# Relative-position scores on their way through DRAM: whole rows of 8 KB at a pitch of 2049, one write per eight heads

## The chip, the cores and the metric

The kernel runs on all 8 cores of one Trainium2 chip. Each core works on two of the sixteen batch elements on its own; no core sends anything to another. The metric is device time in microseconds (us) of the slowest core.

## The reference, cut to what matters

The reference is a decoder of four layers on x of 16 x 128 x 128, each layer an attention, a cross-attention and a feed-forward part with a layer norm ahead of each. The change lies in the attention of the third layer (`_L2_attn_ref`), which adds relative-position scores to the content scores:

```python
rp = (r @ Wr.T).reshape(2 * Lq - 1, H, d_head).transpose(1, 0, 2)
AC = jnp.einsum('bhid,bhjd->bhij', q + u_bias[None, :, None, :], k)
BD = jnp.einsum('bhid,hjd->bhij', q + v_bias[None, :, None, :], rp)
BD = _rel_shift(BD)
attn = jax.nn.softmax((AC + BD) * scale, axis=-1)
out = jnp.einsum('bhij,bhjd->bhid', attn, v)
```

Lq is 128 and H is 16 heads of 8. BD has 255 columns for each query row i; `_rel_shift` takes for row i the 128 columns that begin at 127 - i. Row i is thus shifted by one column against row i - 1.

## The kernel before

Every core holds two batch elements, called lanes 0 and 1 here (a third, narrow lane works for another part of the decoder). All engines run programs that were put in order ahead of time: the table `ORDER` holds one digit per step and engine, and `interleave` takes the next step of the lane that the digit names. An engine goes through its list strictly in that order, and semaphores tie the engines together. TensorE's list (PE in the profile) also holds 110 filler matmuls (L1755), whose results nothing reads; each has a fixed place in the list. For SyncE (SP), which issues the DMAs, the string is "11211000001": lane 1's two writes, one row of other weights (`lifted_row`, L1708), lane 1's two reads, lane 0's two writes and two reads, and at the end the stores of the output (`keep`).

The third layer's attention goes like this in each lane u:

- PE makes the position scores in eight matmul steps (`position_scores`, L431), for four groups of four heads, each in an early and a late half of 128 columns. ScalarE (ACT, L1278) copies the early halves out of PSUM and counts `bd_ready`; VectorE (DVE, L912) copies the late halves and counts `bd_ready_late`. Heads 0 to 7 (plane 0) go to the tile `sx`, heads 8 to 15 (plane 1) to `pT`. Each tile is 128 rows (queries) of 8 heads x 256 columns, f32, so 8 KB a row.
- SP sends each plane to DRAM (`write`) and gets it back (`read`) shifted: DRAM rows are laid out at one pitch and read at a pitch that is one element less, so that row i begins one column further left than row i - 1. The result lands in `sx` (`dshift` is the same tile), 8 heads x 128 columns a plane.
- A row needs 128 of its 256 columns. Before, a plane is written as two DMAs of 64 rows each. The first half of the rows keeps columns 64 to 255, the second half columns 0 to 191 (`REL_KEPT`, 192), and DRAM holds them head by head at a pitch of 192. Each piece is 192 x 4 = 768 bytes. A read is also two DMAs, one per half of the rows, in pieces of 512 bytes.
- The read of plane 0 waits until all four writes of the lane have landed (`bd_out` and `bd_out_late`, 32 each); the read of plane 1 then follows with no wait.
- PE adds the shifted scores into PSUM by a matmul with the identity (`added_positions`, L448): for heads 0 to 7 after plane 0's two reads (`bd_back`), for heads 8 to 15 after plane 1's (`bd_back_late`). The content scores follow (L457), then the softmax on DVE (L904, L905) and ACT (L1284), and the product with the values (L484, L511).

The two waits of PE on the reads are these:

```python
if g == 0:
    self.wait(bd_back[u], 32)
if g == GROUPS // 2:
    self.wait(bd_back_late[u], 32)
self.take_bank(g, probs_ready[u], g + 1)
nc.tensor.matmul(bank(g), ident, dshift[u][:, g * 512:g * 512 + 512], start=True, stop=False)
```

Of the kernel before, what the change touches and what calls it, by code (L numbers as in the profile page):

```python
# [14 lines left out]
F32 = mybir.dt.float32  # L15
# [8 lines left out]
BATCH, SEQ, DIM = 16, 128, 128  # L24
HEADS = 16
# [5 lines left out]
PLANES = 2  # L31
REL = 256
REL_ROWS = SEQ // 2
REL_KEPT = 192
SLOT = 16
GROUPS, PER_GROUP = 4, HEADS // 4
HEAD_TOKENS = 8
# [59 lines left out]
def interleave(order, programs):  # L97

    for lane in order:
        next(programs[int(lane, 16)])  # L100
    for program in programs:
        for _ in program:
            pass
# [14 lines left out]
def decoder_program(nc, dram, cols, out):  # L118

    with ExitStack() as whole:  # L120
# [11 lines left out]
        def own_sems(name):  # L132
            return [sem(f"{name}{u}") for u in OWN_RANGE]
# [41 lines left out]
        bd_out = own_sems("bd_out")  # L175
        bd_out_late = own_sems("bd_out_late")
        bd_back = own_sems("bd_back")
        bd_back_late = own_sems("bd_back_late")
# [94 lines left out]
        position = [sx, pT]  # L273
# [25 lines left out]
        def batch_columns(u):  # L299

            return slice(u * DIM, (u + 1) * DIM)

        def by_head(t, n):
            return t.rearrange("p (h k) -> p h k", h=n)
# [1248 lines left out]
        def stage_matrices(i, n=1):  # L1553
            return stages[:, i * HIDDEN0:(i + n) * HIDDEN0]
# [21 lines left out]
        with nc.Block() as block:  # L1576
# [100 lines left out]
            @block.sync  # L1677
            def _(sp):
                own_columns = slice(0, OWN * DIM)

                def load_tokens(tile, name, s):
                    sp.dma_start(tile[:, own_columns].rearrange("s (b d) -> s b d", b=OWN),
                                 dram[name].rearrange("b s d -> s b d")).then_inc(s, 16)
                    sp.dma_start(tile[0:HEAD_TOKENS, batch_columns(HEAD_LANE)], dram["head_" + name]).then_inc(s, 16)

                def load_later(i):
                    at = slice(later_edges[i], later_edges[i + 1])
                    sp.dma_start(pack["later"][:, at], dram["later"][:, at]).then_inc(later_in[i], 16)

                load_tokens(x_all, "x", x_loaded)  # L1690
                sp.dma_start(pack["first"][:, :], dram["first"]).then_inc(loaded, 16)
                sp.dma_start(wide_in[:, :], dram["wide"]).then_inc(wide_loaded, 16)
                load_tokens(ctx_all, "ctx", ctx_loaded)
                for i, n in STAGES_OF.items():
                    sp.dma_start(stage_matrices(i, n), dram["stages"][:, i * HIDDEN0:(i + n) * HIDDEN0])\
                        .then_inc(stage_in[i], 16)
                    if i == INNER_STAGES:
                        sp.dma_start(bias_rest[:, :], dram["biases"]).then_inc(biases_in, 16)
                        sp.dma_start(mask_raw[:, :], dram["mask"]).then_inc(mask_in, 16)
                sp.dma_start(rel_in[:, :], dram["rel"]).then_inc(rel_loaded, 16)  # L1700
                load_later(1)
                load_later(0)
                load_later(2)

                def lifted_row():

                    sp.wait_ge(lift_ready, len(pieces))
                    sp.dma_start(pack["later"][0:1, 0:n_lifted], dram["lifted"]).then_inc(lifted_in, 16)  # L1708
                    yield

                seen = Seen()

                def write(u, p):
                    sp.wait_ge(bd_ready[u], seen.next(bd_ready[u], 2))
                    sp.wait_ge(bd_ready_late[u], seen.next(bd_ready_late[u], 2))
                    rows = by_head(position[p][u], HEADS // PLANES)
                    for half in range(2):
                        at = slice(half * REL_ROWS, half * REL_ROWS + REL_ROWS)
                        first = REL - REL_KEPT if half == 0 else 0
                        sp.dma_start(dram["shift"][u][p, half].rearrange("h (i c) -> i h c", c=REL_KEPT),  # L1720
                                     rows[at, :, first:first + REL_KEPT]).then_inc((bd_out, bd_out_late)[p][u], 16)

                def read(u, p):

                    if p == 0:
                        sp.wait_ge(bd_out[u], 32)
                        sp.wait_ge(bd_out_late[u], 32)
                    skew = REL_KEPT - 1
                    for half in range(2):
                        at = slice(half * REL_ROWS, half * REL_ROWS + REL_ROWS)  # L1730
                        src = dram["shift"][u][p, half][:, REL_ROWS - 1:REL_ROWS - 1 + REL_ROWS * skew]
                        sp.dma_start(by_head(dshift[u][at, p * HALF:p * HALF + HALF], HEADS // PLANES),
                                     src.rearrange("h (i c) -> i h c", c=skew)[:, :, 0:SEQ])\
                            .then_inc((bd_back, bd_back_late)[p][u], 16)

                def keep(u):
                    sp.wait_ge(x_done[u], 2)
                    sp.dma_start(out[u], x_all[:, batch_columns(u)]).then_inc(stored, 16)

                def lane(u):  # L1740
                    yield write(u, 0)
                    yield write(u, 1)
                    yield read(u, 0)
                    yield read(u, 1)
                    yield keep(u)

                interleave(ORDER["sync"], [lane(u) for u in OWN_RANGE] + [lifted_row()])
                sp.wait_ge(stored, 16 * OWN)
# [492 lines left out]
```

## Time and profile before

| What | us |
|---|---|
| median of 3 runs (lowest to highest) | 303.19 (301.33 to 317.33) |
| the profiled execution, its own time | 300.9 |
| its span on the slowest core (core 2) | 299.1 |
| spans of the eight cores | 295.8 to 299.1 |

The span runs from a core's first to its last instruction; the 1.8 us beside it lie around the program. All rows below are core 2's, in microseconds from the start of its span. PE's 1770 matmuls are busy for 249.5 us of the span, which is 83%; this count includes the fillers.

### The profile page before, as it was taken

The numbers are of one execution on the slowest core, as the hardware profiler recorded it, in microseconds if no ns is written. First come the engines' busy times: TensorE is split into PE (matmuls) and PEld (weight loads), VectorE is DVE, ScalarE is ACT, GpSimd is POOL, SyncE is SP. The second block draws the span as 40 slices with busy tenths as digits, with TensorE's granted clock in tenths as the row PEclk, the third lists the DMA queues.
The fourth block names the chain that finished last, engine by engine and source line by source line (L and its number), as shares of the span: only waits on it lengthen the run. The fifth ranks groups of instructions, "written<-read, shape, count | busy, mean of one in ns | idle before, by whom it ended". The sixth has DMA issues, their size and how long they took to land.

```text
span 299.1 us, 4562 instructions; the slowest of 8 cores (295.8 to 299.1 us)
## 1 busy us (share of the span) xinstructions
PE 249.5 (83%) x1770; PEld 173.8 (58%) x1770; DVE 170.0 (57%) x495; ACT 115.1 (38%) x246; POOL 50.3 (17%) x72
## 2 busy tenths in 40 slices
PE   6659899998899988999999997992831549899996
PEld 6347597675456654466446674561310138789996
DVE  2492578778356568811748777982652646543113
ACT  1113143348513142340214443330385997334230
POOL 4762020032210002010101112007035000100000
PEclk9787989999996999889999999998555556999999
DMA  6999950000000000269640000000000000000000
GB/s 184 308 346 339 334 208 5 0 1 3 0 1 2 0 2 0 45 173 256 143 88 2 1 2 0 2 1 0 0 0 1 2 0 0 2 0 2 0 2 18
DMA packets 11319, 18.52 MB, mean 62 GB/s; under 512 B 561, under 2 KB 9793, under 8 KB 10657
## 3 DMA queue, kind: packets, MB, share of 16 engines
q1 hardware_dynamic: 11298, 18.23, 20.7%
q8 instruction: 14, 0.23, 0.3%
q14 instruction: 7, 0.06, 0.1%
HBM read 14.95 MB, written 3.28 MB: 61 GB/s over the span
## 4 chain that ended last, share of the span: by engine, by line
PE 57%; DVE 18%; ACT 12%; POOL 5%; DMA 3%; issue 2%; SPq 1%; DVEq 0%; ACTq 0%
PE core L457 6%; PE own L1755 6%; PE core L466 5%; PE own L638 5%; PE core L626 5%; POOL hs L1518 4%; PE own L484 4%; DVE pT L905 4%; DVE hs L904 3%; DMA bias_rest<-in_biases 3%; PE core L431 3%; ACT L1492 3%; PE core L1768 3%; PE core L448 2%; PE core L1775 2%
## 5 line engine op out<-in xcount | busy, mean ns | idle before, releaser
L1755 PEld LDWEIGHTS own<-first 128*128 128x128 f32 x220 | 34.8, 220 | 15.1 <-issue 14.8
L1755 PE MATMUL own<-first 128*128 128x128 f32 x220 | 42.3, 318 | 0.0
L1512 POOL TENSOR_TENSOR rs<-mv,minus_half 128x1 f32<-128x1 f32 (+1 forms) x27 | 15.0, 557 | 155.9 <-DVE mv L842 155.9
L904 DVE TENSOR_REDUCE hs<-core 128x4 f32<-128x512 f32 (+1 forms) x44 | 27.9, 635 | 14.5 <-PE core L457 14.3
L466 PE MATMUL core<-first,pT 128*128 128x128 f32 x160 | 28.0, 312 | 5.8 <-DVE pT L905 5.8
L1284 ACT ACTIVATE sx<-core 128x512 f32<-128x512 f32 (+1 forms) x44 | 24.0, 560 | 20.4 <-PE core L466 19.0
L905 DVE TENSOR_TENSOR pT<-core,hs 128x512 f32<-128x512 f32 (+1 forms) x44 | 28.3, 644 | 1.2
L466 PEld LDWEIGHTS core<-first,pT 128*128 128x128 f32 x160 | 21.4, 162 | 11.2 <-DVE pT L905 9.8
L484 PE MATMUL own<-sx,v 128*32 128x128 f32 (+1 forms) x416 | 20.1, 281 | 5.4 <-DVE v L1096 5.4
L1239 ACT COPY xnT<-own 128x128 f32<-128x128 f32 (+1 forms) x24 | 6.2, 257 | 41.6 <-PE own L365 41.6
L1006 DVE SCALAR_TENSOR_TENSOR x_all<-own,gate,x_all 128x128 f32<-128x128 f32 x32 | 11.2, 349 | 18.5 <-PE own L638 17.7
L457 PE MATMUL core<-kX,qk 32*128 32x512 f32 (+1 forms) x88 | 21.5, 613 | 0.0
L484 PEld LDWEIGHTS own<-sx,v 128*32 128x32 f32 (+1 forms) x416 | 13.9, 113 | 12.7 <-DVE v L1096 7.4
L1525 POOL TENSOR_TENSOR kX<-qk,first 128x512 f32<-128x512 f32 x10 | 10.8, 1078 | 47.5 <-ACT qk L1251 43.4
L626 PE MATMUL core<-xnT,later 128*128 128x128 f32 x128 | 16.7, 276 | 0.0
L626 PEld LDWEIGHTS core<-xnT,later 128*128 128x128 f32 x128 | 15.4, 192 | 0.1
L848 DVE TENSOR_SCALAR xn<-x_all,mv,rs 128x128 f32<-128x128 f32 (+2 forms) x27 | 10.0, 369 | 7.8 <-POOL rs L1512 7.3
L679 PE MATMUL own<-first,pT 128*128 128x128 f32 x4 | 1.4, 448 | 14.8 <-DVE pT L1062 14.8
L1518 POOL TENSOR_TENSOR hs<-hs,minus_half 128x32 f32<-128x32 f32 x2 | 11.8, 5884 | 7.7 <-DVE hs L1044 7.7
L365 PE MATMUL own<-first,xn 128*128 128x128 f32 (+1 forms) x24 | 7.7, 322 | 5.9 <-DVE xn L848 4.0
L1492 ACT ACT_TABLE_LOAD x9 | 11.5, 1283 | 1.5 <-PEq L2227 0.7
L431 PE MATMUL core<-rel,qvT 32*128 32x512 f32 x32 | 11.3, 625 | 0.5 <-DVE sx L912 0.4
(266 smaller groups left out, 441.3 us busy)
## 6 DMA issues: line engine op xcount, KB each, us to landing
later<-in_later SPq DMA_DIRECT2D x1, 2404.5 KB, 21.4
later<-in_later SPq DMA_DIRECT2D x1, 2244.0 KB, 27.5
stages<-in_stages SPq DMA_DIRECT2D x2, 1024.0 KB, 13.4
later<-in_later SPq DMA_DIRECT2D x1, 2048.0 KB, 32.7
sx<-shift SPq DMA_DIRECT2D x8, 256.0 KB, 5.3
shift<-sx SPq DMA_DIRECT2D x4, 384.0 KB, 5.6
shift<-pT SPq DMA_DIRECT2D x4, 384.0 KB, 4.8
stages<-in_stages SPq DMA_DIRECT2D x2, 512.0 KB, 9.5
```

The costliest lines, as they stand in the source:

```text
L431: nc.tensor.matmul(bank(b), qvT[u][group_rows(g), later:later + SEQ], head_positions(later)[group_rows(g), :], start=True, stop=True)\
L457: nc.tensor.matmul(by_head(out, PER_GROUP), qk[u][group_rows(g), 0:n], masked_keys(u)[group_rows(g)], start=mask is None, stop=True).then_ ...
L466: last = nc.tensor.transpose(out, rows, ident)
L484: last = nc.tensor.matmul(own[u][rows:rows + 32, t * 128:t * 128 + n], v32[u][0:n, pair, 2 * b:2 * b + 2, :], sx[u][0:n, h * 128:h * 128 + ...
L626: last = nc.tensor.matmul(plane(bank(2 * u + e % 2), c), field("L3_ffn_W1")[:, a:a + 128], xnT[u][:, :], start=True, stop=True)
L904: yield from self.after(nc.vector.tensor_reduce(m, s, AX, ALU.max))
L905: nc.vector.tensor_tensor(group_heads(summed[u], g, n), s, per_head(m, n), ALU.subtract)\
L1284: nc.scalar.activation(group_heads(sx[u], g, n), group_heads(core, g, n), ACT.Exp, scale=HSCALE)\
L1492: nc.scalar.preload_act_table_set(name)
L1512: nc.gpsimd.tensor_tensor(rs[u][0:n, 1:2], mv[u][0:n, 1:2], minus_half[0:n, :], ALU.pow).then_inc(rstd_ready[u], 1)
L1518: nc.gpsimd.tensor_tensor(hs[u][:, 2 * HEADS:4 * HEADS], hs[u][:, 0:2 * HEADS], minus_half[:, :].to_broadcast([SEQ, 2 * HEADS]), ALU.pow). ...
L1755: nc.tensor.matmul(filler_out[:, 0:128], ident, ident, start=True, stop=True)
```

## The change

Each plane is written by one DMA of all 128 rows, with all 256 columns of its 8 heads, so 8192 bytes a row. DRAM holds row after row at a pitch of 2049 elements (8196 bytes) and no longer head by head. The read steps through it at 2048 elements a row, so that a row again begins one column further left than the one ahead of it; it is still two DMAs of 64 rows in pieces of 512 bytes. The read of plane 0 waits for plane 0's write alone, the read of plane 1 for plane 1's.

```diff
-REL_KEPT = 192
+REL_PITCH = 2049
...
                 def write(u, p):
                     sp.wait_ge(bd_ready[u], seen.next(bd_ready[u], 2))
                     sp.wait_ge(bd_ready_late[u], seen.next(bd_ready_late[u], 2))
-                    rows = by_head(position[p][u], HEADS // PLANES)
+                    rows = dram["shift"][u][p].rearrange("(i c) -> i c", c=REL_PITCH)
+                    sp.dma_start(rows[:, 0:REL_PITCH - 1], position[p][u][:, :]).then_inc((bd_out, bd_out_late)[p][u], 16)
+
+                def read(u, p):
+
+                    sp.wait_ge((bd_out, bd_out_late)[p][u], 16)
+                    skew = REL_PITCH - 1
+                    src = dram["shift"][u][p, SEQ - 1:SEQ - 1 + SEQ * skew].rearrange("(i h c) -> i h c", i=SEQ, c=REL)
                     for half in range(2):
                         at = slice(half * REL_ROWS, half * REL_ROWS + REL_ROWS)
-                        first = REL - REL_KEPT if half == 0 else 0
-                        sp.dma_start(dram["shift"][u][p, half].rearrange("h (i c) -> i h c", c=REL_KEPT),
-                                     rows[at, :, first:first + REL_KEPT]).then_inc((bd_out, bd_out_late)[p][u], 16)
-
-                def read(u, p):
-
-                    if p == 0:
-                        sp.wait_ge(bd_out[u], 32)
-                        sp.wait_ge(bd_out_late[u], 32)
-                    skew = REL_KEPT - 1
-                    for half in range(2):
-                        at = slice(half * REL_ROWS, half * REL_ROWS + REL_ROWS)
-                        src = dram["shift"][u][p, half][:, REL_ROWS - 1:REL_ROWS - 1 + REL_ROWS * skew]
                         sp.dma_start(by_head(dshift[u][at, p * HALF:p * HALF + HALF], HEADS // PLANES),
-                                     src.rearrange("h (i c) -> i h c", c=skew)[:, :, 0:SEQ])\
-                            .then_inc((bd_back, bd_back_late)[p][u], 16)
+                                     src[at, :, 0:SEQ]).then_inc((bd_back, bd_back_late)[p][u], 16)
...
-    dram["shift"] = [nc.dram_tensor(f"shift_{u}", (PLANES, 2, HEADS // PLANES, REL_ROWS * REL_KEPT), F32,
-                                     kind="Internal").ap()
+    dram["shift"] = [nc.dram_tensor(f"shift_{u}", (PLANES, SEQ * REL_PITCH), F32, kind="Internal").ap()
```

Only SP's list of instructions changes. This is what it holds for lanes 1 and 0 before, from the first write to the last read; the number at a semaphore's end is the lane, and a wait stands at the row ahead of which it is made:

```order
L1720 DMA shift<-sx 64x8x192 [waits bd_ready_late1,bd_ready1]
L1720 DMA shift<-sx 64x8x192
L1720 DMA shift<-pT 64x8x192 [waits bd_ready_late1,bd_ready1]
L1720 DMA shift<-pT 64x8x192
L1708 DMA later<-in_lifted 1x4488 [waits lift_ready]
L1732 DMA sx<-shift 64x8x128 [waits bd_out_late1,bd_out1]
L1732 DMA sx<-shift 64x8x128 x3
L1720 DMA shift<-sx 64x8x192 [waits bd_ready_late0,bd_ready0]
L1720 DMA shift<-sx 64x8x192
L1720 DMA shift<-pT 64x8x192 [waits bd_ready_late0,bd_ready0]
L1720 DMA shift<-pT 64x8x192
L1732 DMA sx<-shift 64x8x128 [waits bd_out_late0,bd_out0]
```

And this is the same stretch of SP's list in the changed kernel:

```order
L1717 DMA shift<-sx 128x2048 [waits bd_ready_late1,bd_ready1]
L1717 DMA shift<-pT 128x2048 [waits bd_ready_late1,bd_ready1]
L1708 DMA later<-in_lifted 1x4488 [waits lift_ready]
L1726 DMA sx<-shift 64x8x128 [waits bd_out1]
L1726 DMA sx<-shift 64x8x128
L1726 DMA sx<-shift 64x8x128 [waits bd_out_late1]
L1726 DMA sx<-shift 64x8x128
L1717 DMA shift<-sx 128x2048 [waits bd_ready_late0,bd_ready0]
L1717 DMA shift<-pT 128x2048 [waits bd_ready_late0,bd_ready0]
L1726 DMA sx<-shift 64x8x128 [waits bd_out0]
L1726 DMA sx<-shift 64x8x128
L1726 DMA sx<-shift 64x8x128 [waits bd_out_late0]
```

Four write instructions a lane have become two, and the one wait ahead of four reads has become a wait ahead of each pair of reads. The order of planes, lanes and the lifted row is as it was.

## Rows read from the trace of the kernel before

**Rows 1.** The page's first line: the span and the instructions.
```profile
span 299.1 us, 4562 instructions; the slowest of 8 cores (295.8 to 299.1 us)
```

**Rows 2.** The chain of waits, 136 to 156 us: start, length, what.
```profile
138.19 1.05 PE core L431 x2
139.24 1.31 PE own L1755 x10
140.55 1.72 PE core L448 x4
...
143.78 1.91 PE core L448 x4
...
151.59 0.38 ACT sx L1289
...
152.02 0.44 PE own L511 x2
152.46 1.89 PE core L448 x4
...
155.40 0.63 PE core L448
```

**Rows 3.** L448 asked by source: the idle time of its engine ahead of it, times.
```profile
  issue: 3.4, 10
```

**Rows 4.** The timeline of SP, 100 to 165 us: start, length, what.
```profile
123.93 1.34 SPq L1720 DMA_DIRECT2D shift<-sx  x2
126.69 2.13 SPq L1720 DMA_DIRECT2D shift<-pT  x2
128.86 0.66 SPq L1708 DMA_DIRECT2D later<-in_lifted  x1
132.82 2.63 SPq L1732 DMA_DIRECT2D sx<-shift  x4
135.55 1.27 SPq L1720 DMA_DIRECT2D shift<-sx  x2
140.04 1.25 SPq L1720 DMA_DIRECT2D shift<-pT  x2
145.66 2.63 SPq L1732 DMA_DIRECT2D sx<-shift  x4
```

**Rows 5.** SP's waits, 100 to 165 us: in total, times, longest.
```profile
SPq L1727 <- DMA shift<-pT: 7.5, 2, 4.3
```

**Rows 6.** Lane 1's DMAs, a window each (123.5, 124.9, 128.3, 135.0): us to landing last.
```profile
shift<-sx SPq DMA_DIRECT2D x1, 384.0 KB, 4.1
...
shift<-sx SPq DMA_DIRECT2D x1, 384.0 KB, 5.1
...
shift<-pT SPq DMA_DIRECT2D x1, 384.0 KB, 5.5
...
sx<-shift SPq DMA_DIRECT2D x1, 256.0 KB, 5.6
```

**Rows 7.** Lane 0's DMAs, likewise (windows at 141.0, 146.5 and 148.0).
```profile
shift<-pT SPq DMA_DIRECT2D x1, 384.0 KB, 4.9
...
sx<-shift SPq DMA_DIRECT2D x1, 256.0 KB, 6.0
...
sx<-shift SPq DMA_DIRECT2D x1, 256.0 KB, 6.6
```

**Rows 8.** VectorE's timeline, 131 to 141 us: the copies that release lane 0's writes.
```profile
133.74 0.69 DVE L912 COPY sx<-core 128x512 f32<-128x512 f32 x1 [0.17 <-PE core L431]
...
139.28 0.69 DVE L912 COPY pT<-core 128x512 f32<-128x512 f32 x1 [3.81 <-PE core L431]
```

**Rows 9.** Three stretches with this traffic; the last columns are clock, DMA share, GB/s.
```profile
126.00:129.00 3.00, 3.00 (x16) 2.86 (x15) 0.88 (x3) 0.54 (x2) 0.09 (x1) 0.52 0.88 212
140.00:142.00 2.00, 2.00 (x9) 1.16 (x9) 0.00 (x0) 0.00 (x0) 0.00 (x0) 1.00 1.05 338
150.00:152.00 2.00, 1.97 (x37) 1.42 (x34) 0.00 (x0) 0.97 (x2) 0.00 (x0) 1.00 1.10 215
```

## The prediction

> **What bounds the kernel now.** I began with the page's first line, a span of 299.1 us on the slowest core [rows 1], and went on to the chain of waits around the round trip through DRAM. There PE follows itself from 138.19 to past 146 us without a gap: position scores, ten filler instructions, and at 140.55 the first added positions of lane 1 (L448), at 143.78 the second [rows 2]. The reader is to see that no DMA stands ahead of either. For lane 0 the chain runs over ACT's copy of lane 1's values (151.59, 0.38 long) and lane 1's L511 (152.02 + 0.44 = 152.46) straight into L448 at 152.46; the second one begins at 155.40 [rows 2]. Four instants thus matter: the reads have to be home at 140.55 and 143.78 (lane 1), 152.46 and 155.40 (lane 0). L448's engine was idle 3.4 us ahead of it in ten gaps, all put down to issue and none to a transfer [rows 3]. Earlier reads let PE do nothing sooner, since its order is fixed and fillers fill the time.
>
> Then I asked SP's side: when the writes go out, when the reads do, and what SP waits for [rows 4], which is plane 1's writes, 7.5 us in two waits, 4.3 the longest [rows 5]. So the wait that the change shortens is real on SP. How near its end comes to PE's four instants is read from the landings. Lane 1's last read goes out at 132.82 + 3 x 0.66 = 134.8 (four issues in 2.63 us) [rows 4] and lands 5.6 later [rows 6], at 140.4: 3.4 us ahead of 143.78. Lane 0's second read goes out at 145.66 + 0.66 = 146.3 [rows 4] and lands after 6.0 us [rows 7], at 152.3, some 0.1 us ahead of need. Its fourth goes out at 147.6 and lands after 6.6 [rows 4, 7], at 154.2: 1.2 us ahead. Lane 0 is on time, but barely; a later landing costs at once.
>
> **The change part by part.** First, issues. Two write instructions fall away per lane, four in all, at about 0.65 us of SP each (1.34 / 2 and 1.27 / 2) [rows 4]: 2.6 us of SP's time, none on the chain, worth 0. One of them ends earlier what stands ahead of the lifted row (L1708), which goes out 1.5 us sooner, at about 127.3; I find no one waiting for it here, so 0.
>
> Second, the writes themselves. Bytes per lane grow from 4 x 384 KB to 2 x 1024 KB, a third more, in pieces of 8 KB in place of 768 bytes. No row of before has such a write, so I bound it. The two stretches in which the traffic is writes alone moved 212 and 338 GB/s [rows 9]; 1024 KB is 1.05 MB, so the transfer T takes 3.1 us at the one and 4.95 at the other. What lies around a transfer: a 384 KB write that went out alone landed after 4.1 us [rows 6], of which 0.39 MB at those rates are 1.2 or 1.9, leaving 2.9 or 2.2. One whole write then lands 6.0 to 7.1 us after its issue. For comparison, the pair of halves that it replaces landed 0.67 + 5.1 = 5.8 us after the first issue [rows 4, 6]. I take 338 GB/s and 6.0 us: the 212 come from a stretch that holds the traffic's start, with the DMAs at 0.88 of their time, the 338 from one in which they are full at 1.05 [rows 9].
>
> Third, the waits. I follow the DMAs as if each had to let the one ahead pass.
> Lane 1: plane 0's write goes out at 123.93 as now, since the copies release it, and lands at 129.9. Plane 1's goes out at 126.69 [rows 4] and lands a T later than that, at 133.0 (its two halves now: 127.3 + 5.5 = 132.8 [rows 4, 6]). Plane 0's reads go out at 129.9, 2.9 us sooner, but their bytes stand behind plane 1's write; 0.52 MB at the 215 GB/s of reads [rows 9] is 2.4 us, so they land near 135.4, needed at 140.55. Plane 1's go out at 133.0 and 133.65, and with the 6.0 us of lane 0's second read [rows 7], the dearer neighbour, land by 139.65, needed at 143.78. Nothing of lane 1 is late.
> Lane 0: the copy that releases plane 0's write ends at 133.74 + 0.69 = 134.43 [rows 8]. SP, held by lane 1's reads until 135.55 now [rows 4], is free at 134.3, so this write leaves 1.1 us sooner; behind lane 1's reads it lands by 139.65 + 3.1 = 142.75. Plane 1's write is released at 139.28 + 0.69 = 139.97 [rows 8], as now, goes out at 140.04 [rows 4] and lands at 146.0 (now 140.7 + 4.9 = 145.6 [rows 4, 7]). Plane 0's reads no longer wait for that: they go out at 142.8, and land behind plane 1's write at 148.4, 4.1 us ahead of 152.46. Plane 1's go out at 146.0 and 146.65 (now 147.0 and 147.6) and land by 152.65, 2.7 us ahead of 155.40.
>
> What stands behind the new waits on SP: lane 0's writes behind lane 1's second wait, with 0.1 us to spare (134.3 against 134.43); the output stores, over a hundred microseconds later.
>
> The sum: issues 0, writes 0, waits 0, PE's order unmoved; 300.9 + 0 = 300.9 us, the profiled execution's own time. The other ends: below, all of the 3.4 us of idle time ahead of L448 [rows 3] could in truth be transfers, which would give 297.5. Above, with T = 4.95: lane 1's plane 1 lands at 136.0, its reads by 142.7, 1.1 us before need; lane 0's writes queue behind them to 147.6 and 152.6, and its last read lands at 152.6 + 0.65 + 6.0 = 159.3, 3.9 us too late: 304.8. Every 0.1 us of T adds 0.4 there, since four writes stand in a row.
>
> **A rule to weigh.** The writes of before start at multiples of 768 bytes, those of after at multiples of 8196, and the 512-byte reads, off such boundaries in both kernels, ran at 215 GB/s [rows 9]. The Trainium skill (DMA: Bandwidth & Descriptors, section Bandwidth) says that a descriptor which doesn't start at a 256-byte boundary begins its transactions at the boundary below, and pays for the unused bytes. For rows of 8 KB that is about one transaction more in 33, an estimate by that page; T would grow by some 3%, and the sum would stay at 300.9. No row here shows a write of that kind, so I keep the case below and give it less than I would without the rule.
>
> **The rivals.**
> (A) The rows off the grid are written at half of 338 GB/s, 169: T is 6.2 us, and the four writes in a row make lane 0's last read late by 3.9 + 4 x 1.25 = 8.9 us; PE stands at its second L448 and nothing gives that back: 309.8. It decides from T = 5.5 us, or 191 GB/s. For it: bytes grow by a third, and 212 GB/s is not far above [rows 9]. Against it: 338 GB/s in pieces ten times smaller. 11%.
> (B) The reads suffer. Rows that are read side by side now begin exactly 8192 bytes apart, where they were 764 apart. The Trainium skill (DMA: Bandwidth & Descriptors, section Latency and other measured facts) tells of copies that fell from 207 to 103 GB/s as the row pitch went from 512 KiB to 4 MiB, and calls the mechanism inferred. No run here shows it, and 8 KB lies far below. At half of 215 GB/s a pair of reads takes 4.9 us and not 2.4; lane 1's pair, lane 0's two pairs each add 2.4, 7.2 in all, less the 2.7 to spare: 4.5 late, 305.4. 7%.
> (C) The reads hold PE in the gaps that the view calls issue: 297.5 [rows 3]. For it: lane 0's second read lands 0.1 us ahead of need [rows 2, 7]. Against it: nine other gaps of the same kind. 8%.
> (D) The change doesn't do what it says, as plane 0's reads stand behind plane 1's write in the queues and land no sooner than if they had waited. This costs nothing either way, and is in the sum already.
>
> **How the numbers follow.** The forecast, no change that can be told, 70%, with its slow end at 304.8 in it; A 11%; B 7%; C 8%; a gain by something that I don't see 4%. A measurement of this kernel tells about 2% from no change, 6 us. B and C lie within that: same 0.70 + 0.07 + 0.08 = 0.85, slower 0.11, faster 0.04. The profiled execution is 0.4 us below the lowest of the three runs shown and 2.3 below their median of 303.19; I predict 300.9 + 0.6 = 301.5, between it and them. The range goes from C, 297.5 + 0.6 = 298, to 308, over the slow end and B and partly towards A.
>
> **What would show it.** Right: SP issues lane 0's plane-0 reads near 143 us, one write lands after some 6 us, no wait of PE on sx<-shift, and L448 still begins right behind L511. Wrong: a write of 1024 KB that needs over 8 us, lane 0's plane-1 reads going out after 149, or DMA named ahead of L448.

## The result, and the profile after

The changed kernel takes 308.24 us (median of 4 runs, 305.64 to 310.09), the kernel before on the same chip 302.38. The ratio is 1.0147, with a 95% interval of 1.0089 to 1.0206: slower by 1.5%, and the interval does not reach 1, where 301.5 us and no change had been predicted. The ratio, like all ratios below, compares the executions in the faster of two states that the chip shows, while the medians are over all. The profiled execution takes 305.64 us, 4.7 more than that of before.

The page of the changed kernel shows the slowest core (core 3) and, in its last part, the DMAs: issues, KB each, us to landing.

```profile
span 303.8 us, 4556 instructions; the slowest of 8 cores (296.8 to 303.8 us)
...
PE 52%; DVE 17%; ACT 12%; DMA 9%; POOL 5%; issue 2%; SPq 2%; DVEq 0%; ACTq 0%
...
shift<-sx SPq DMA_DIRECT2D x2, 1024.0 KB, 10.1
shift<-pT SPq DMA_DIRECT2D x2, 1024.0 KB, 10.4
sx<-shift SPq DMA_DIRECT2D x8, 256.0 KB, 5.2
```

DMA now stands for 9% of the chain of waits (3% on the page of before). A write lands after 10 us, where 6.0 to 7.1 had been worked out; a read lands as ever (5.3 before). The four writes one by one (the landings from a window each, at 122.5, 125.5, 136.1 and 138.9 us):

```profile
shift<-sx SPq DMA_DIRECT2D x1, 1024.0 KB, 8.7
...
shift<-pT SPq DMA_DIRECT2D x1, 1024.0 KB, 9.2
...
shift<-sx SPq DMA_DIRECT2D x1, 1024.0 KB, 11.5
...
shift<-pT SPq DMA_DIRECT2D x1, 1024.0 KB, 11.7
```

SP's timeline shows what follows, against [rows 4]:

```profile
125.52 0.33 SPq L1717 DMA_DIRECT2D shift<-pT  x1
...
131.43 4.47 SPq L1726 DMA_DIRECT2D sx<-shift  x4
136.00 0.55 SPq L1717 DMA_DIRECT2D shift<-sx  x1
138.83 0.33 SPq L1717 DMA_DIRECT2D shift<-pT  x1
147.53 4.18 SPq L1726 DMA_DIRECT2D sx<-shift  x4
```

Lane 0's reads begin to go out at 147.53, 11.5 us after plane 0's write, and in front of them SP waits for that write alone. In the kernel before all four went out from 145.66 on (core 2). PE's weight loads at lane 0's L448, with the idle time ahead of each and its releaser, show the price; in [rows 2] no transfer stood ahead of L448:

```profile
150.80 0.20 PEld L511 LDWEIGHTS own<-first,sx 128*128 128x128 f32 x2 [0.24 <-ACT sx L1289]
153.82 0.30 PEld L448 LDWEIGHTS core<-sx,first 128*128 128x128 f32 x2 [2.81 <-DMA sx<-shift]
...
156.46 0.50 PEld L457 LDWEIGHTS core<-kX,qk 32*128 32x128 f32 x4 [1.48 <-issue]
158.46 0.50 PEld L448 LDWEIGHTS core<-sx,first 128*128 128x128 f32 x2 [1.50 <-issue]
```

PE stands 2.8 us for lane 0's first reads. That is not all: from the first load of L448 to that of the second group it then takes 158.46 - 153.82 = 4.64 us, where it took 155.33 - 152.36 = 2.97 on core 2 before, and a load of 0.30 becomes one of 0.50. The stretches of core 3 tell why (in order: length, PE, PEld, DVE, ACT and POOL busy, granted clock, DMA share, GB/s):

```profile
123.00:125.00 2.00, 2.00 (x9) 1.15 (x7) 1.49 (x5) 0.58 (x1) 0.55 (x1) 0.81 0.82 307
125.00:129.00 4.00, 3.91 (x23) 3.68 (x23) 0.70 (x2) 1.33 (x5) 1.04 (x1) 0.67 0.99 166
139.00:141.00 2.00, 2.00 (x9) 1.04 (x8) 0.00 (x0) 0.00 (x0) 0.00 (x0) 1.00 1.07 357
141.00:145.00 4.00, 4.00 (x17) 1.59 (x15) 2.34 (x4) 0.00 (x0) 0.00 (x0) 1.00 1.00 182
...
152.00:155.00 3.00, 1.18 (x3) 0.68 (x4) 1.03 (x4) 0.00 (x0) 0.55 (x1) 0.99 1.15 192
155.00:157.00 2.00, 2.00 (x4) 0.50 (x4) 0.00 (x0) 0.00 (x0) 0.00 (x0) 0.50 0.08 12
157.00:161.00 4.00, 4.00 (x7) 1.17 (x4) 2.37 (x4) 0.00 (x0) 0.00 (x0) 0.50 0.00 0
```

The same core in the kernel before ran at full clock there:

```profile
155.00:161.00 6.00, 6.00 (x42) 3.81 (x41) 5.07 (x8) 2.94 (x8) 1.04 (x1) 1.00 0.01 3
```

After PE has stood still, its granted clock falls from 1.00 to 0.50, so from 2.4 to 1.2 GHz, until 161 us. Wait and clock together cost this core more than the wait alone. The same table shows the writes themselves. Lane 1's, with no read beside them, flow at 307 GB/s at first and then at 166; around lane 0's, where the tail of lane 1's reads is still in the first stretch, it is 357 and then 182, with the DMAs full at 1.00 of their time. Before, a stretch of writes ran at 338 [rows 9].

### The profile page after: what moved, and what is told of

Same layout as the page of the kernel before. It is cut to its first block, busy times and chain, and to the rows that moved or that the text cites. A ratio compares the mean times of both kernels' runs of the same rounds, so it can differ in the third digit from the quotient of the medians.

```text
span 303.8 us, 4556 instructions; the slowest of 8 cores (296.8 to 303.8 us)
## 1 busy us (share of the span) xinstructions
PE 251.3 (83%) x1770; PEld 172.1 (57%) x1770; DVE 168.6 (55%) x495; ACT 115.1 (38%) x246; POOL 50.2 (17%) x72
## 4 chain that ended last, share of the span: by engine, by line
PE 52%; DVE 17%; ACT 12%; DMA 9%; POOL 5%; issue 2%; SPq 2%; DVEq 0%; ACTq 0%
PE core L457 6%; PE own L638 5%; PE own L1748 5%; PE core L626 4%; PE core L466 4%; POOL hs L1518 4%; DMA shift<-sx 4%; DVE pT L905 3%; DVE hs L904 3%; PE own L484 3%; DMA bias_rest<-in_biases 3%; ACT L1492 3%; PE core L1761 2%; PE core L431 2%; PE core L448 2%
## 5 line engine op out<-in xcount | busy, mean ns | idle before, releaser
L1748 PEld LDWEIGHTS own<-first 128*128 128x128 f32 x220 | 33.9, 215 | 15.2 <-issue 14.9
L1748 PE MATMUL own<-first 128*128 128x128 f32 x220 | 41.4, 312 | 0.0
L466 PE MATMUL core<-first,pT 128*128 128x128 f32 x160 | 26.6, 301 | 4.8 <-DVE pT L905 4.8
L466 PEld LDWEIGHTS core<-first,pT 128*128 128x128 f32 x160 | 20.4, 156 | 10.3 <-DVE pT L905 9.2
L457 PE MATMUL core<-kX,qk 32*128 32x512 f32 (+1 forms) x88 | 23.6, 685 | 0.0
L1006 DVE SCALAR_TENSOR_TENSOR x_all<-own,gate,x_all 128x128 f32<-128x128 f32 x32 | 11.2, 349 | 18.5 <-PE own L638 17.7
L448 PE MATMUL core<-sx,first 128*128 128x512 f32 x16 | 10.2, 770 | 2.6 <-DMA sx<-shift 2.6
L1492 ACT ACT_TABLE_LOAD x9 | 11.5, 1283 | 1.5 <-PEq L2220 0.7
## 6 DMA issues: line engine op xcount, KB each, us to landing
shift<-sx SPq DMA_DIRECT2D x2, 1024.0 KB, 10.1
stages<-in_stages SPq DMA_DIRECT2D x2, 512.0 KB, 10.1
```

The lines of the kernel that those rows point to most:

```text
L457: nc.tensor.matmul(by_head(out, PER_GROUP), qk[u][group_rows(g), 0:n], masked_keys(u)[group_rows(g)], start=mask is None, stop=True).then_ ...
L466: last = nc.tensor.transpose(out, rows, ident)
L1492: nc.scalar.preload_act_table_set(name)
L1748: nc.tensor.matmul(filler_out[:, 0:128], ident, ident, start=True, stop=True)
```

## The experiments

Theory G was that rows which begin off a 256-byte grid are written slowly (the rival A of the prediction). It stood against the third more bytes or pieces of 8 KB as such (S in the expectations), reads at a pitch of 8192 bytes (R), and reads that disturb writes (W). G fell in the second set, and theory N took its place: two neighbouring rows that share a small unit of memory.

### First set: one part of the change at a time

Pitch 2112 and pitch 2051 differ from the changed kernel in the pitch. A row keeps its 2048 columns, and the read's view is written with the new pitch:

```diff
-REL_PITCH = 2049
+REL_PITCH = 2112
...
-                    sp.dma_start(rows[:, 0:REL_PITCH - 1], position[p][u][:, :]).then_inc((bd_out, bd_out_late)[p][u], 16)
+                    sp.dma_start(rows[:, 0:HEADS // PLANES * REL], position[p][u][:, :]).then_inc((bd_out, bd_out_late)[p][u], 16)
...
-                    src = dram["shift"][u][p, SEQ - 1:SEQ - 1 + SEQ * skew].rearrange("(i h c) -> i h c", i=SEQ, c=REL)
+                    src = dram["shift"][u][p, SEQ - 1:SEQ - 1 + SEQ * skew].rearrange("(i c) -> i c", c=skew)
+                    src = by_head(src[:, 0:HEADS // PLANES * REL], HEADS // PLANES)
```

> The changed kernel with a pitch of 2112 elements (8448 bytes, a multiple of 256) in place of 2049; the reads step by 2111. Bytes, pieces of 8 KB, order and waits are those of the changed kernel. Theory G (rows that begin off a 256-byte grid are written slowly): the four writes of 1024 KB land after about 6 us in place of 10.1 to 10.4, PE never waits for sx<-shift, time about 302. Rival S (the 8 KB piece itself, or the third more bytes): writes still land after 10 us, time about 307 to 308. Rival R (reads at a pitch of 8192 bytes): writes stay at 10 us, the reads get quicker than the 5.2 us median.

Measured: 303.15 us, ratio 0.9983 (0.9949 to 1.0017). The whole loss is gone with the same bytes, pieces and waits. The DMAs of the slowest core:

```profile
shift<-sx SPq DMA_DIRECT2D x2, 1024.0 KB, 4.4
shift<-pT SPq DMA_DIRECT2D x2, 1024.0 KB, 5.1
```

So neither the bytes nor the 8 KB piece cost any time here: such a write lands sooner than the 6.0 us that I had taken as its quick end.

> The changed kernel with a pitch of 2051 (8204 bytes, off the grid as 2049 is); the reads step by 2050 elements, so 8200 bytes and no power of two. Theory G: as the changed kernel, writes land after about 10 us, time about 307 to 308. Rival R (the reads' pitch of 8192 bytes is what costs): reads land sooner than 5.2 us and the time falls to 304 or less. Rival S: as the changed kernel.

Measured: 313.47 us, ratio 1.0298 (1.0233 to 1.0362), slower still than pitch 2049 and above the 307 to 308 expected. The writes of the profiled execution (316.64 us) land after 9.8 and 17.7 us on its slowest core. The reads' pitch is no power of two here, so it isn't that (rival R, B in the prediction).

Waits alone, in the kernel before:

```diff
-                    if p == 0:
-                        sp.wait_ge(bd_out[u], 32)
-                        sp.wait_ge(bd_out_late[u], 32)
+                    sp.wait_ge((bd_out, bd_out_late)[p][u], 32)
```

> The kernel before with the change's waits alone: each pair of reads waits for its own plane's two writes of 384 KB. Theory G and rival S, which put the whole loss on the writes: time as before, 301 to 303, lane 0's last read home 1 to 3 us sooner than 154.2 or about equal. Rival W (reads that go out while the next plane's write is in flight slow that write): plane 1's writes of 384 KB land after more than 5.5 us, and the time is 304 or more.

Measured: 303.04 us, ratio 0.9995 (0.9962 to 1.0027); the writes land after 4.6 and 4.8 us. Rival W is out, and the part of the change that lies in the waits is worth nothing by itself.

Bytes alone, in the kernel before (the read's start moves by 64 columns in the first half to match):

```diff
-REL_KEPT = 192
+REL_KEPT = 256
...
-                        src = dram["shift"][u][p, half][:, REL_ROWS - 1:REL_ROWS - 1 + REL_ROWS * skew]
+                        begin = SEQ - 1 - half * REL_ROWS
+                        src = dram["shift"][u][p, half][:, begin:begin + REL_ROWS * skew]
```

> The kernel before with all 256 columns kept: as many bytes as in the changed kernel (4 writes of 512 KB a lane and not 384), in pieces of 1024 bytes, head by head, on the 256-byte grid, with the waits of before. Theory G: the bytes alone are cheap, a pair of halves lands 6.5 to 7 us after its first issue, lane 0's last read some 1 to 2 us later than before, time 302 to 304. Rival B (a third more bytes is what the memory does not take): pairs land after 10 us or so, time 307 or more.

Measured: 306.44 us, ratio 1.0103 (1.0060 to 1.0146), between the two expectations; both missed. The DMAs of the slowest core show halves of 512 KB that land after 6.7 and 7.1 us:

```profile
shift<-sx SPq DMA_DIRECT2D x4, 512.0 KB, 6.7
shift<-pT SPq DMA_DIRECT2D x4, 512.0 KB, 7.1
```

Its waits show what came of it (us in total, times, longest):

```profile
PEld core L448 <- DMA sx<-shift: 2.2, 1, 2.2
```

A third more bytes in pieces of 1 KB, sent as halves, is thus not free. In pieces of 8 KB, sent as one write at a good pitch, it is.

### Second set: the grid, or something else

The kernel with pitch 2112 was changed in one thing each: before's waits; pitch 2064; pitch 2056; and a start 4 bytes later for every row (`[p, 1:1 + SEQ * REL_PITCH]` for the write, the read one element later too).

> Pitch 2112 with the waits of before: plane 0's reads wait for both planes' writes. Theory G with a part for the waits: writes still land after 5 to 6 us, but all four reads go out only when the later write is home, at some 145.5, so lane 0's last read lands about 2 us later than with pitch 2112 alone and some cores wait 1 to 2 us at L448 as with 256 columns kept (306.4); time 304 to 306. Rival N (the waits are worth nothing once the writes are quick): 303, as with pitch 2112 alone (303.15).

Measured: 303.11 us, ratio 1.0009 (0.9974 to 1.0043). My expectation missed and its rival held: with quick writes and all fillers in place, it doesn't matter which wait is used.

> Pitch 2064: 8256 bytes, a multiple of 64 and not of 256. If what costs is a row that begins inside a 64-byte unit, the writes land after 5 to 6.5 us as at pitch 2112, time 302 to 304. If every row has to begin on the 256-byte grid, they land after 9 to 10.5 us, time 306 or more.

> Pitch 2056: 8224 bytes, a multiple of 32 and not of 64. If the unit is 32 bytes or less, the writes land after 5 to 6.5 us, time 302 to 304; if it is 64 bytes or more, every second row or more is off, and they land after 8 us or more, time 305 or more.

Measured, one execution each: 302.06 and 300.68 us, beside 302.77 of before; on the slowest core the writes land after 5.4 and 4.4 us at pitch 2064, 4.4 and 5.0 at 2056. Rows need not begin at a multiple of 256 bytes, nor of 64.

> Pitch 2112, but every row begins 4 bytes behind the 256-byte grid, the reads likewise one element later. Theory G: the writes are slow again, 9 us or more, time 306 or more, though pitch and bytes are those of the quick kernel. Rival P (it is the pitch that counts, rows a little over 8192 bytes apart, and not where a row begins): the writes land after 5 to 6.5 us, time 302 to 304.

Measured: 300.39 us, and theory G falls. Every row begins off every grid, and the time is no longer for it, in one execution. On the slowest core, which has the quickest writes of the eight here, they land so:

```profile
shift<-sx SPq DMA_DIRECT2D x2, 1024.0 KB, 5.2
shift<-pT SPq DMA_DIRECT2D x2, 1024.0 KB, 5.8
```

Over the eight cores a write takes 6.5 us in the mean, against 5.4 at pitch 2112 on the grid and 9.2 in the changed kernel: slower than on the grid, and far from the loss.

What remained: at 2049 and 2051 the gap between one row's end and the next row's start is 4 or 12 bytes, so that the two share some unit of memory; or the start that moves from row to row.

### Third set: sharing, or a start that moves

> Pitch 2113: row i begins 4 x i bytes behind the grid as at 2049, but 260 bytes lie between the end of one row and the start of the next, where at 2049 there are 4. Theory N (two neighbouring rows that share a unit of memory, written by two DMA engines or at two times, hold each other up): writes as with the constant offset of 4 bytes, landing after 5.5 to 8 us, time 301 to 304. Rival V (rows whose start changes from row to row against the grid): as the changed kernel, writes land after 9 us or more, pieces of 8 KB take some 480 ns in the mean, time 306 or more.

Measured: 303.06 us, ratio 0.9996 (0.9965 to 1.0027). The starts move by 4 bytes a row exactly as at 2049, and nothing is lost once 260 bytes lie between rows:

```profile
shift<-sx SPq DMA_DIRECT2D x2, 1024.0 KB, 5.3
shift<-pT SPq DMA_DIRECT2D x2, 1024.0 KB, 5.5
```

> The changed kernel, pitch 2049, with the waits of before: plane 0's reads wait for both planes' writes. If the slow writes are slow by themselves: they land after 9 to 10.5 us as in the changed kernel, lane 0's reads all go out near 148, its plane 0 comes home later than in the changed kernel and the time is 308 to 311. If reads that run beside the writes make these slow (rival W again, for long writes): the writes land after 8 us or less and the time falls to 305 or less.

Measured: 313.46 us (307.29 to 316.53) against 303.15 of before, above the 308 to 311 expected. The four runs lie 9 us apart, so I read only that it isn't quick. The writes of the profiled execution land after 11.0 and 12.1 us on the slowest core, before any of a lane's reads go out: reads of the same lane beside the writes are not what makes these slow, and the late wait doesn't help.

The last kernels of this question put the rows end to end, at pitch 2048, and move all of them together by 0, 4, 16 or 32 bytes. Where rows abut, the offset alone says whether two rows meet inside a unit:

```diff
-REL_PITCH = 2049
+REL_PITCH = 2048
...
-                    rows = dram["shift"][u][p].rearrange("(i c) -> i c", c=REL_PITCH)
+                    rows = dram["shift"][u][p, 1:1 + SEQ * REL_PITCH].rearrange("(i c) -> i c", c=REL_PITCH)
...
+                    whole = dram["shift"][u][p, 1 + SEQ - 1:]
+                    src = bass.AP(whole.tensor, whole.offset, [[skew, SEQ], [REL, HEADS // PLANES], [1, SEQ]])
```

> Pitch 2048: rows begin on the 256-byte grid and abut, with no byte between them; the reads step by 2047. Theory N (two rows that share a unit of memory): no unit is shared, the writes land after 4 to 6.5 us, time 301 to 304. Rival D (what costs is that rows lie close together, so that the next row's first bytes follow the last row's end at once): slow as the changed kernel, 8 us or more, 306 or more.

Measured: 303.00 us, ratio 0.9977 (0.9939 to 1.0015). The DMAs of its slowest core:

```profile
shift<-sx SPq DMA_DIRECT2D x2, 1024.0 KB, 5.1
shift<-pT SPq DMA_DIRECT2D x2, 1024.0 KB, 4.6
```

> Pitch 2048 with every row 4 bytes behind the grid: rows abut in the midst of a unit, and all have the same start against the grid. Theory N: each inner boundary is a unit that two rows share, so the writes are slow, landing after 8 to 11 us, time 306 or more. Rival V (only starts that change from row to row cost): as with the constant offset at pitch 2112, 5.5 to 8 us, 301 to 304.

Measured: 311.89 us, ratio 1.0286 (1.0207 to 1.0365). The DMAs of its slowest core:

```profile
shift<-sx SPq DMA_DIRECT2D x2, 1024.0 KB, 9.2
shift<-pT SPq DMA_DIRECT2D x2, 1024.0 KB, 10.7
```

And PE's wait there, from the view of waits:

```profile
PEld core L448 <- DMA sx<-shift: 3.5, 1, 3.5
```

Four bytes of offset about double the landing and cost 3%, with no change in bytes, pitch, pieces, order or waits. At pitch 2112 the same four bytes cost nothing.

> Pitch 2048 with every row 16 bytes behind the grid. Theory N with a unit of 32 bytes or more: slow, the writes land after 8 us or more. With a unit of 16 bytes or less: 4 to 6.5 us.

> Pitch 2048 with every row 32 bytes behind the grid. Theory N with a unit of 64 bytes or more: slow, the writes land after 8 us or more. With a unit of 32 bytes: 4 to 6.5 us.

Measured, one execution each beside 303.62 of before: 306.01 us at 16 bytes, with writes that land after 10.1 and 12.5 us on the slowest core; 303.31 us at 32 bytes, with 4.6 and 5.4. Rows may meet at a multiple of 32 bytes and not in the midst of 32. The unit is 32 bytes, as far as one execution each shows it; the landings of these two lie far apart on the eight cores too (9.7 and 5.5 us in the mean). No kernel here has rows that end off the 32-byte grid and lie more than 12 but less than 256 bytes apart; that closeness without a shared unit is harmless is thus shown for rows on that grid alone.

### Fourth set: what the change was good for

With a good pitch the round trip is shorter than before, and the time is the same, as PE's fillers take the same room. So 18 of the 110 fillers were taken out (`FILLERS` 92, and the digit 8 at these places of the order), 16 of them between lane 0's first position score and lane 1's first added positions, two behind these. The computation is otherwise whole.

> Pitch 2064 with each plane's own wait, and 18 of PE's 110 fillers taken out: those between lane 0's position scores and lane 1's added positions, 4.2 us of the chain before; no computed value changes. If the round trip is no longer what sets the time there: lane 0's plane-1 write goes out 2 to 3 us sooner, its reads come home before PE needs them, and the time falls by 2 to 4 us against before, 299 to 301. Rival: PE waits at L448 for the reads or for copies what it saved, or its granted clock falls without the fillers: 302 to 304.

> The kernel before with the same 18 fillers taken out, its writes and waits as they were. If before's round trip is as long as the fillers hide: PE waits at lane 0's L448 for sx<-shift for 1 to 3 us of the 4.2 saved, time 301 to 303. Rival: as quick as the one with pitch 2064, 299 to 301, so that own waits and whole rows are worth nothing even then.

Measured: at pitch 2064 297.21 us, ratio 0.9780 (0.9726 to 0.9833), the quickest of all and below the 299 to 301 expected; with before's writes and waits 302.17, ratio 0.9967 (0.9933 to 1.0000). PE's longest waits at L448 on the slowest core of each, pitch 2064 first, and below them the same for before's writes:

```profile
PEld core L448 <- DMA sx<-shift: 1.6, 1, 1.6
```

```profile
PEld core L448 <- DMA sx<-shift: 4.6, 1, 4.6
```

The waits are those of lane 1's first L448. The kernel before gives back there what the fillers had taken, on all eight cores (2.5 to 6.8 us); the one at pitch 2064 waits longer than 0.9 us on this core alone. Which part of the change does this?

> The kernel before (halves of 64 rows, 192 columns) with each plane's own wait and the 18 fillers taken out. If the wait is the part of the change that is worth something: lane 1's reads go out some 3 us sooner, hardly any core waits at L448, and the time comes near the 297.2 of pitch 2064 with fewer fillers: 296 to 299. If whole rows are that part: cores wait at L448 for 2 us or more as with before's waits, 301 to 303.

> Pitch 2064, whole rows, with the waits of before and the 18 fillers taken out. If the own waits are what pays: reads of lane 1 go out 3 us later, PE waits at L448 on most cores, 300 to 302. If whole rows at a pitch that shares no unit are what pays: 296 to 299.

Measured: own waits alone 300.10 us, ratio 0.9889 (0.9846 to 0.9931); whole rows alone 302.05, ratio 0.9940 (0.9895 to 0.9984). The expectations named one part as the payer, and both were too simple. With fewer fillers the ratios, each to the kernel before on its own chip, are 0.9967 with neither, 0.9940 with whole rows, 0.9889 with own waits, 0.9780 with both. Whole rows alone can't be told from neither by the time, as the intervals overlap; both together gain clearly more than either. The traces show the path. Counted from the issue of lane 1's first write, its first reads go out after 8.9 us with neither, 7.2 with whole rows, 6.0 with own waits and 4.2 with both, and the idle time ahead of lane 1's first L448 is 3.9, 2.8, 2.3 and 0.9 us (means of the eight cores).

## Why the prediction was wrong

- **The step that failed is the second, the writes themselves.** It gave T as 3.1 to 4.95 us and a landing of 6.0 to 7.1. It is 8.7 to 11.7 on the slowest core. The upper bound came from two stretches of before [rows 9] whose pieces, at multiples of 768 bytes, share no 32-byte unit; those of pitch 2049 do. The bounds described bytes, and the cost lay at the rows' ends. The pieces of before lie end to end too, but they meet on the 32-byte grid: no write of before has two pieces in one unit, and the prediction should have said so.
- **The rule.** By the Trainium skill (DMA: Bandwidth & Descriptors, section Bandwidth), a descriptor that starts off the 256-byte grid begins at the boundary below and pays for the unused bytes. The prediction worked out an estimate of some 3% of T from it, and lowered rival A for it. Where rows share nothing, the time bears that out: pitch 2113 and the offset of 4 bytes at pitch 2112 cost none, though the landing grows by more than the estimate, from 5.4 us to 5.8 and 6.5 (means of the eight cores, one execution each). But the case here was another, and the rule was no reason against a slow write. A different rule has the same number: the Trainium skill (Collectives: The Full Stack, section Rules for kernel authors) asks for the buffers of collectives to be aligned to 32 bytes, to prevent a read-modify-write. The runs agree on the 32 bytes where two rows meet, and not that a start off them costs time by itself (offset of 4 bytes at pitch 2112); that a read-modify-write stands behind it, they don't show.
- **Rival A** had the rate nearly right (169 GB/s against 182 in the stretch), and its 309.8 us lies nearest to the 308.24 measured. That is in part luck: its loss of 8.9 us is too large beside 308.24 - 302.38 = 5.9, or the 1.5% of the ratio. Its cause, rows off the grid, was not the cause, and on core 3 its place was one step off: PE stood at lane 0's first L448, as plane 0's reads went out at 147.53 and not at 142.8.
- **The price of a wait** left the clock out. Of what core 3 loses at lane 0, 2.8 us is the wait, and 4.64 - 2.97 = 1.7 us is lost up to the second group of L448, much of it at 0.50 of the clock; this group then takes 3.54 us in the chain of waits, and 1.92 in that of before.
- **Right:** issues at nothing (a write's issue fell from 0.65 to 0.33 us, or 0.55 for one of four, unseen by PE); waits at nothing with the fillers in place (0.9995 alone); the reads' pitch, rival B, is harmless; rival C is out, since at pitch 2112 lane 0's first reads are home 4.9 us ahead of L448 and not 1.0 (means of the eight cores), and nothing is gained (0.9983).
- **D had the price right and the mechanism wrong.** With the fillers in place, reads that go out sooner are worth nothing, but they do land sooner: at pitch 2112 with before's waits lane 0's first reads are home 2.4 us ahead of L448, with own waits 4.9. With fewer fillers that is worth time (0.9940 against 0.9780).
- **The step of the sum that decided it** was already in the text: 0.4 us of lateness for each 0.1 us of T. With so steep a slope, T deserved a wider range than two rows of another kind of write gave it.

## What to carry to other kernels

When rows are laid out in DRAM at a pitch that skews them, choose the pitch so that no 32 bytes belong to two rows: a pitch of 2056 does the same work as 2049 (one reads at the pitch less one), at half the landing time. A round trip that is hidden behind a fixed order gains nothing by being shorter until what hides it is taken out, and then the order has to be tried with both. When an operation is bounded by rows of its kind, compare where its pieces begin and end too, not only their size and sum.

## What the runs showed of the hardware

- Two neighbouring 8 KB rows that share a 32-byte unit of DRAM make a write of 1024 KB land after 9.1 to 11.0 us and not 4.8 to 6.5 (means of all writes of the eight cores, one execution each): at pitch 2049 and at offsets of 4 and 16 bytes where rows abut; not where rows abut at an offset of 0 or 32 bytes, nor at pitches 2056, 2064, 2112 and 2113. Not each such write is slow: at pitch 2049 lane 1's first one lands after 4.8 and 4.6 us on cores 2 and 4. How the memory handles the shared unit was not to be seen.
- The number of shared units does not set the cost. If the DRAM tensor begins on the 32-byte grid, six of eight row ends share one at pitch 2049 and four of eight at pitch 2051, which costs twice as much (1.0298 against 1.0147). Why stays open.
- The slow writes start quickly, at 307 GB/s in lane 1, and run at 166 in the four microseconds after that.
- At a good pitch, 1024 KB in pieces of 8 KB land after 4.8 to 6.3 us in the mean where rows begin on the 32-byte grid, about when one of a pair of 384 KB writes in pieces of 768 bytes does (5.2 before); one of a pair of 512 KB in pieces of 1 KB took 6.5.
- A wait of 2.8 us at PE was followed by some 6 us at half its clock, at a place where the kernel before ran at full clock. That the wait lowered the clock is likely and not shown: core 6 waited 1.2 and 1.6 us in the same execution and stayed at 1.00, and at pitch 2112 core 7 ran at 0.50 from 136 to 145 us, busy all the time, with no wait of L448.
